# Expert coefficients applied to the outputs, and products of a constant tile in TensorE's idle stretches

## What was changed

The coefficients no longer scale the hidden blocks. Each expert's down products are summed in a pair of PSUM banks of its own (two pairs taken in turn in layer 0, three in layer 2); VectorE multiplies the finished pair by the expert's coefficients, and GpSimd adds the result to the sum in SBUF, for all experts but the first and the last. The last product is added by TensorE in the closing transposes, which are now matmuls with the identity, and which also take in the biases. The remainders of the hidden blocks are computed on VectorE in both stages, those of the weights on GpSimd in both; in layer 2, ScalarE rounds the hidden blocks. The routing is cut into five steps that VectorE does between jobs 0 and 5, the coefficients are turned behind job 8 (layer 0) or 6 (layer 2), and all eight rows are spread over the partitions by DMA. The exponentials of layer 0's router are powers on GpSimd. The scaling and rounding of layer 1's weights, which VectorE does between layer 0's jobs, starts at job 20 and is cut finer.

Apart from this, TensorE multiplies a 128x128 tile of ones by itself, 6 to 46 times in a row, at eleven places ahead of a wait; nothing reads the results.

```diff
-PIECE_AT = {0: [0, 1, 2, 3, 4, 5], 2: [0, 3]}
+PIECE_AT = {0: [0, 1, 2, 3, 4, 5], 2: [0, 2]}
+ROUTE_AT = {0: (0, 1, 2, 3, 5), 2: (0, 1, 2, 3, 5)}
+COEF_AT = {0: 8, 2: 6}
+TAKE_AT = {0: (12, 14, 14, 16), 2: (8, 9, 11, 12)}
...
+        def experts_taken(layer, j):
+
+            at, first = TAKE_AT[layer][0:2], TAKE_AT[layer][2:4]
+            return [(e, n) for e in range(E) for n in range(2) if j == (JOBS[layer] * e + at[n] if e else first[n])]
+
+        def sums(layer, e):
+
+            return (OB, MB)[e % 2] if layer == 0 else (OB, TP, MB)[e % 3]
 
...
+            experts(0, 2)
+            sp.wait_ge(scores_ready, N8)
+            for b in range(NB):
+                stack_keys(1, b)
             store_coefficients(0, 0)
-            spread_coefficients(0, 1)
-            for e in range(2, E):
+            for e in range(3):
                 spread_coefficients(0, e)
+            for e in range(3, E):
                 experts(0, e)
-                if e < 2 + NB:
-                    sp.wait_ge(scores_ready, N8)
-                    stack_keys(1, e - 2)
+                spread_coefficients(0, e)
...
-            m = moe[0]
-            for j in range(E * 8):
-
-                e, n = j // 8, j % 2
-                if j < 2:
-                    emptied(pool, f"cwB0.{n}")
-                elif e >= 1 and j % 8 == 0:
-                    pool.wait_ge(cw_loaded[e], 16)
-                pool.wait_ge(m["mixed"], j + 1)
-                if j >= 2:
-                    pool.wait_ge(m["lo"], j - 1)
-                nc.gpsimd.tensor_tensor(PT[:, j % 2, :], PR[:, j % 2, :], cwB[:, e, 512 * n:512 * n + 512],
-                                        ALU.mult).then_inc(m["scaled"], 1)
-                if e + 1 < E and j % 8 in PIECE_AT[0]:
-                    split_piece(e + 1, PIECE_AT[0].index(j % 8))
+                split_piece(0, 0, k)
+
+            def exponentials(n):
+
+                pool.wait_ge(router_in, n + 1)
+                nc.gpsimd.tensor_tensor(rw[:, 1, :], base[:], rw[:, 0, :], ALU.pow).then_inc(router_exp, 1)
+
+            def add_expert(layer, e, n):
+
+                m, half = moe[layer], xnT[:, 512 * n:512 * n + 512]
+                pool.wait_ge(m["weighed"], 2 * (e - 1) + n + 1)
+                pool.wait_ge(m["summed"], 2 * (e - 1) + n + 1)
+                nc.gpsimd.tensor_tensor(half, half, Sx[:, n, :], ALU.add).then_inc(m["summed"], 1)
+
+            pool.wait_ge(pool_consts, 8)
+            exponentials(0)
+            for k in range(PIECES[0]):
+                split_piece(0, 1, k)
+            for e in range(E):
+                if e + 2 < E:
+                    for k in range(PIECES[0]):
+                        split_piece(0, e + 2, k)
+                for n in range(2 if 0 < e < E - 1 else 0):
+                    add_expert(0, e, n)
...
             m = moe[2]
-            for j in range(E * 4):
-
-                pool.wait_ge(m["hi"], j + 1)
-                if j >= 4:
-                    pool.wait_ge(m["down"], j - 3)
-                hi, lo, rows = hidden2(j)
-                nc.gpsimd.tensor_tensor(lo, rows, hi.bitcast(F32), ALU.subtract).then_inc(m["lo"], 1)
+            for k in range(PIECES[2]):
+                split_piece(2, 0, k)
+            for e in range(1, 4):
+                for k in range(PIECES[2]):
+                    split_piece(2, e, k)
+            for e in range(1, E):
+                for k in range(PIECES[2]):
+                    if e + 3 < E:
+                        split_piece(2, e + 3, k)
+                    if e < E - 1:
+                        add_expert(2, e, k)
...
                     if j >= 1:
-                        act.wait_ge(m["scaled"], j)
+                        act.wait_ge(m["mixed"], j)
                         if j >= 3:
                             act.wait_ge(m["down"], j - 2)
-                        nc.scalar.activation(hh[:, (j - 1) % 2, :], PT[:, (j - 1) % 2, :], ACT.Copy) \
+                        nc.scalar.activation(hh[:, (j - 1) % 2, :], PR[:, (j - 1) % 2, :], ACT.Copy) \
                             .then_inc(m["hi"], 1)
+                    take_coefficients(0, j)
                     next_piece(0, j)
 
             def experts2():
 
                 m = moe[2]
-                for j in range(E * 4):
-                    e, c = j // 4, j // 2 % 2
-                    act.wait_ge(m["gate"], j + 1)
-                    if j >= 2:
-                        act.wait_ge(m["scaled"], j - 1)
-                    nc.scalar.activation(sg[:, j % 2, :], SC[j % 2], ACT.Gelu, bias=gb1[:, e, c:c + 1]) \
-                        .then_inc(m["act"], 1)
-                    if j == 1:
-                        first_coefficients(2)
+                for j in range(E * 4 + 1):
+                    if j < E * 4:
+                        e, c = j // 4, j // 2 % 2
+                        act.wait_ge(m["gate"], j + 1)
+                        if j >= 4:
+                            act.wait_ge(m["lo"], j - 3)
+                        nc.scalar.activation(hidden2(j)[2], SC[j % 2], ACT.Gelu, bias=gb1[:, e, c:c + 1]) \
+                            .then_inc(m["act"], 1)
+                    if j >= 1:
+                        hi, _, rows = hidden2(j - 1)
+                        act.wait_ge(m["act"], j)
+                        if j >= 5:
+                            act.wait_ge(m["down"], j - 4)
+                        nc.scalar.activation(hi, rows, ACT.Copy).then_inc(m["hi"], 1)
+                    take_coefficients(2, j)
                     next_piece(2, j)
-
-            def take_sums(layer):
-
-                for n in range(2):
-                    act.wait_ge(moe[layer]["down"], E * (8 if layer == 0 else 4) - 1 + n)
-                    nc.scalar.activation(xnT[:, 512 * n:512 * n + 512], OB[n], ACT.Copy) \
-                        .then_inc(moe[layer]["summed"], 1)
-
-            def router(n):
-                act.wait_ge(router_in, n + 1)
-                if n == 1:
-                    nc.scalar.activation(lg[:], lg[:], ACT.Exp).then_inc(router_exp, 1)
-                else:
-                    nc.scalar.activation(rw[:, 1, :], rw[:, 0, :], ACT.Exp).then_inc(router_exp, 1)
...
+            def weigh_expert(layer, j):
+
+                for e, n in experts_taken(layer, j):
+                    weigh(layer, e, n)
+
+            def weigh(layer, e, n):
+
+                m = moe[layer]
+                dve.wait_ge(m["down"], JOBS[layer] * (e + 1) - 1 + n)
+                if n == 0:
+                    dve.wait_ge(cw_loaded[e], 16 * (1 + layer // 2))
+                if e >= 2:
+                    dve.wait_ge(m["summed"], 2 * (e - 1) + n + 1)
+                first = e == 0
+                nc.vector.tensor_tensor(xnT[:, 512 * n:512 * n + 512] if first else Sx[:, n, :], sums(layer, e)[n],
+                                        cwB[:, e, 512 * n:512 * n + 512], ALU.mult) \
+                    .then_inc(m["summed" if first else "weighed"], 1)
 
             def experts0():
 
                 m = moe[0]
-                for j in range(E * 8 + 1):
+                for j in range(E * 8 + 9):
                     if j < E * 8:
                         e, c = j // 8, j // 2 % 4
                         dve.wait_ge(m["act"], j + 1)
                         dve.wait_ge(m["up"], j + 1)
                         if j >= 2:
-                            dve.wait_ge(m["scaled"], j - 1)
+                            dve.wait_ge(m["hi"], j - 1)
+                            dve.wait_ge(m["lo"], j - 1)
                         nc.vector.scalar_tensor_tensor(PR[:, j % 2, :], TP[j % 2], hb2[:, e, c:c + 1], sg[:, j % 2, :],
                                                        ALU.add, ALU.mult).then_inc(m["mixed"], 1)
                     quantize(j)
-                    if j >= 1:
+                    if 1 <= j <= E * 8:
                         dve.wait_ge(m["hi"], j)
                         if j >= 3:
                             dve.wait_ge(m["down"], j - 2)
                         k = (j - 1) % 2
-                        nc.vector.tensor_tensor(hl[:, k, :], PT[:, k, :], hh[:, k, :].bitcast(F32), ALU.subtract) \
+                        nc.vector.tensor_tensor(hl[:, k, :], PR[:, k, :], hh[:, k, :].bitcast(F32), ALU.subtract) \
                             .then_inc(m["lo"], 1)
-
-            def split_piece(e, k):
-
-                m, s, a = moe[2], e % 2, PIECE * k
-                dve.wait_ge(m["w_hi"], PIECES[2] * e + k + 1)
-                nc.vector.tensor_tensor(wl[:, s, a:a + PIECE], ring[:, s, a:a + PIECE],
-                                        wh[:, s, a:a + PIECE].bitcast(F32), ALU.subtract).then_inc(m["w_lo"], 1)
+                    route(0, "router0.0", br0, j)
+                    weigh_expert(0, j)
 
             def experts2():
 
                 m = moe[2]
-                for j in range(E * 4):
-                    e, n = j // 4, j % 2
-                    if j < 2:
-                        emptied(dve, f"cwB2.{n}")
```

(161 more changed lines are left out.)

15 lines of the change are left out of this document (3 added, 12 removed).

## The program it belongs to

```python
# layer 0
logits = xt @ Wr + br
pr, idx = jax.lax.top_k(logits, 2)
w = jax.nn.softmax(pr, axis=-1)
cw = jnp.einsum('tk,tke->te', w, onehot)
for e in range(8):                       # hidden width 512
    h = jax.nn.silu(xt @ W1[e] + b1[e]) * (xt @ W2[e] + b2[e])
    y = y + (h @ W3[e] + b3[e]) * cw[:, e:e + 1]
# layer 2
probs = jax.nn.softmax(x @ Wg + bg, axis=-1)
top1 = jnp.argmax(probs, axis=-1)
for e in range(8):                       # hidden width 256
    coef = jnp.where(top1 == e, probs[..., e], 0.0)[..., None]
    h = jax.nn.gelu(x @ W1[e] + b1[e], approximate=False)
    out = out + coef * (h @ W2[e] + b2[e])
```

## The kernel as it stood

| | before |
|---|---|
| median of three runs | 852.4 us (850.61 to 854.36) |
| profiled execution, its time | 847.66 us |
| span of that profile | 845.8 us |
| PE busy | 704.0 us (83%), 3938 matmuls |
| DVE busy | 598.4 us (71%) |
| ACT busy | 409.0 us (48%) |
| POOL busy | 331.2 us (39%) |
| mean granted TensorE clock | 0.909 of full speed |

### One profiled run, no edit

One profiled execution on the slowest core, in us unless ns is written; L12 is line 12 of the kernel. 1 busy time (PEld: TensorE's weight loads), 2 busy tenths in 40 slices (PEclk: granted clock), 3 DMA queues, 4 the chain that ended last, 5 costly groups with the idle time before them and its releaser, 6 DMA issues.

```text
span 845.8 us, 12642 instructions
## 1 busy us (share of the span) xinstructions
PE 704.0 (83%) x3938; PEld 536.2 (63%) x3938; DVE 598.4 (71%) x1664; ACT 409.0 (48%) x858; POOL 331.2 (39%) x336
## 2 busy tenths in 40 slices
PE   4878997898889998533799977877979999999993
PEld 2667997666667675411699965544327777777772
DVE  6445788578887775767899967998752266666674
ACT  3556774455555654331466624333553344555530
POOL 2213222397789971101000004776352234444321
PEclk9988999799999998865699988999995599999996
DMA  4997996363311000001500024200400000000000
GB/s 148 281 288 229 298 297 194 85 186 91 90 64 38 0 14 12 1 0 32 144 1 2 1 73 147 76 25 1 100 0 1 1 1 4 4 5 5 4 4 6
DMA packets 45180, 62.47 MB, mean 74 GB/s; under 512 B 6178, under 2 KB 26746, under 8 KB 43962
## 3 DMA queue, kind: packets, MB, share of 16 engines
q1 hardware_dynamic: 45114, 61.67, 24.3%
HBM read 43.24 MB, written 16.32 MB: 70 GB/s over the span
## 4 chain that ended last, share of the span: by engine, by line
PE 50%; DVE 17%; POOL 10%; issue 9%; ACT 3%; POOLq 0%; DVEq 0%; ACTq 0%
PE ps L1649 8%; PE ps L1677 8%; PE ps L1669 7%; POOL PT L635 4%; PE ps L1638 4%; POOL hl_more L657 3%; POOL hl L657 2%; PE ps L1768 2%; PE ps L1640 2%; PE ps L1639 2%; PE ps L1770 2%; PE ps L1769 2%; DVE PR L1301 2%; DVE hl L1309 2%; DVE PT L1114 2%
## 5 line engine op out<-in xcount | busy, mean ns | idle before, releaser
L734 ACT ACTIVATE PR<-Sx,smin 128x256 f32<-128x256 f32 (+1 forms) x264 | 102.3, 447 | 58.4 <-DVE smin L1099 56.8
L1649 PE MATMUL ps<-in_front,PR 128*128 128x128 f32 x656 | 110.9, 295 | 2.0 <-ACT PR L734 2.0
L1669 PE MATMUL ps<-v,PT 128*128 128x96 f32 x768 | 105.1, 282 | 6.6 <-DVE PT L1114 6.4
L635 POOL TENSOR_TENSOR PT<-PR,arenaA 128x512 f32<-128x512 f32 x64 | 94.1, 1477 | 37.4 <-DVE PR L1301 34.9
L1669 PEld LDWEIGHTS ps<-v,PT 128*128 128x128 f32 x768 | 98.3, 200 | 10.1 <-DVE PT L1114 9.9
L1649 PEld LDWEIGHTS ps<-in_front,PR 128*128 128x128 f32 x656 | 78.1, 150 | 30.3 <-issue 25.4
L1309 DVE TENSOR_TENSOR hl<-PT,hh 128x512 fp32r<-128x512 f32 x64 | 68.8, 1074 | 36.4 <-ACT hh L852 30.4
L1114 DVE COPY PT<-ps 128x512 f32<-128x512 f32 x132 | 90.4, 685 | 5.7 <-PE ps L1649 5.3
L734 ACT ACTIVATE PR<-ps,smin 128x512 f32<-128x512 f32 x64 | 43.9, 687 | 97.6 <-DVE smin L1105 70.6
L1105 DVE TENSOR_REDUCE smin<-ps 128x1 f32<-128x512 f32 x64 | 43.3, 678 | 65.3 <-PE ps L1640 65.3
L587 POOL TENSOR_TENSOR rstd<-veps,mhalf 128x4 f32<-128x4 f32 x16 | 16.4, 1026 | 156.4 <-DVE veps L1035 156.4
(11 more groups left out here) (311 smaller groups left out, 1517.5 us busy)
## 6 DMA issues: line engine op xcount, KB each, us to landing
relpos<-arenaB SPq DMA_DIRECT2D x48, 256.0 KB, 4.5
arenaB<-relpos SPq DMA_DIRECT2D x48, 256.0 KB, 4.2
arenaA<-cwd SPq DMA_DIRECT2D x14, 512.0 KB, 5.2
ring<-in_f_dram SPq DMA_DIRECT2D x24, 256.0 KB, 3.8
arenaA<-qpd SPq DMA_DIRECT2D x24, 192.0 KB
arenaA<-kpd SPq DMA_DIRECT2D x24, 192.0 KB
ring<-in_g_dram SPq DMA_DIRECT2D x16, 128.0 KB, 2.2
qpd<-ring SPq DMA_DIRECT2D x8, 192.0 KB, 2.7
```

Of the source, the lines that this page charges most:

```text
L635: nc.gpsimd.tensor_tensor(PT[:, j % 2, :], PR[:, j % 2, :], cwB[:, e, 512 * n:512 * n + 512], ALU.mult).then_inc(m["scaled"], 1)
L734: ins = nc.scalar.activation(PR[:, u % 2, k * w:(k + 1) * w], src[:, k * w:(k + 1) * w], ACT.Exp, bias=smin[:, u % 2, k:k + 1], scale=-1.0)
L1649: ins = nc.tensor.transpose(TP[u % 2][:, P * k:P * k + P], PR[:, u % 2, P * k:P * k + P], ident[:])
L1669: ins = nc.tensor.matmul(OB[grp % 2][:, 9 * hh:9 * hh + WIDE], pt, v9[:, a:a + WIDE], start=(jt == 0), stop=(jt == last))
```

## Measured

Run time went down by 4.6%.

The kernel after takes 811.15 us (median of four runs, 809.83 to 818.44) against 851.5 us before on the same chip: ratio 0.954, interval 0.949 to 0.960, so 4.6% faster, some 40 us. The profiled execution is the slowest of the four, 818.44 us with a span of 816.5 us; before it was 847.66 us with 845.8 us, so the two traces differ by 29 us; some 5 of the 7 us between this execution and the median are found in one place further down.

What follows compares the result with a forecast made beforehand. It took both expert stages to be bound by the chain between gate and down, not TensorE. Gains of 25 (layer 0), 16 (layer 2), 13 (layer 3) and 6 us elsewhere sum to 60: 792 us, range 774 to 818.

Steps and rivals of the forecast that it cites:

- the likeliest case: Whole kernel: 792 us predicted, with a chance of 0.96 of being faster by over 0.5%.
- The pace of layer 0's jobs: Layer 0's experts: without GpSimd's product 2.2 us a job, 25 us less after the closing sum's cost.
- Layer 2's jobs: Layer 2's experts: about 1.6 us a job set by ScalarE, 16 us less; routing 3 us, mostly in the stage sums.
- its sentence on the other side: Expert stages: late coefficients through DRAM and VectorE-GpSimd contention leave no gain, constant products delay work: 860 us; slower 0.02.
- The closing sum: End of layer 0's expert stage: 3 us more, already taken off the 25 us; none named for layer 2.
- Layer 3: Start of layer 3's attention: constant products fill pauses of 2.0 and 1.5 us and keep the clock up, 13 us less.
- The other stretches: Turns ahead of the experts, at 0.50 from 504 to 510 us, and layer 1's feed-forward: 6 us less together.

## Review

### Why the time was in the range and 19 us above the likeliest case

**Main cause.** The kernel became 4.6% faster (851.5 to 811.15 us) for two reasons that add up. Layer 3's attention does not start at half the clock any more: with only 15 constant products in two pauses, the kernel before went from 848.0 to 830.9 us, and its 40 us at a granted clock of 0.50 were gone. And the expert jobs run near TensorE's own pace, with GpSimd's product in no job any more: with the coefficients moved and no constant products it went from 848.0 to 835.5 us. That run moves the engines of the remainders and the routing too; that GpSimd's product was the weightiest of these is read from the trace and not tested by itself. Of what the jobs gave, two thirds went back in the closing sums, the products that add up the experts at the end of a stage, and this is why 40 us were gained and not 60. By the traces, from the router's products to the last down product layer 0 went from 171.1 to 145.4 us and layer 2 from 83.6 to 65.3 us, 44 us less; from there to the end of the closing sum layer 0 went from 1.7 to 14.0 us and layer 2 from 1.4 to 17.8 us, 29 us more (in three other kernels with this sum layer 0's took 9.3 us, and it would be 24 us more).

**The sum, term by term.** The prediction added up 25 us in layer 0, 16 in layer 2 with its routing, 13 in layer 3 and 6 elsewhere. The two traces differ by 13.3 in layer 0, 1.9 in layer 2, 15.6 in layer 3 and 1.6 between the expert stages, less 3.1 us that were lost ahead of layer 0's router: 29.3 us. That the time fell inside a range of 44 us says little of the terms: the gain of either expert stage was put far too large.

**The pace of layer 0's jobs: held.** The prediction had layer 0 bound by GpSimd's product and VectorE's remainder, and 2.2 us a job after. Its 64 jobs take 142 us from the first expert product at 157.4 us, 2.22 us each, where TensorE's nine products need 2.07. VectorE's remainder fell from a mean of 1.07 to 0.87 us; one at a time it still takes between 0.68 and 1.78 us. In the middle of the stage (187 to 296 us) the 15 of 51 that took 1.1 us or more all lay beside a GpSimd instruction, and all 17 with none beside them took 0.68 to 0.69 us. The Trainium skill, in "GPSIMD Engine Reference", Key points, says that GpSimd shares its SBUF interfaces with VectorE and contends with instructions of two SBUF inputs. The trace agrees, as this remainder is such an instruction, though 19 others beside GpSimd took no more than 0.73 us.

**Layer 2's jobs: the bound was wrong, the gain about right.** The prediction gave 1.6 us a job, bound by ScalarE, though its two terms for it (0.69 and 0.63 us) come to less than TensorE's 1.38. From 532 to 552 us 86 matmuls pass, 14.3 jobs of six, 1.40 us each: that is TensorE's own pace; ScalarE is busy 17.9 of the 20 us. Part of this was lost at the start, where the clock stood at 0.64 from 490 to 509 us, and at the fifth expert, whose weights came behind four coefficient rows spread over the partitions. With these weights fetched ahead of the coefficients the stage took 75.8 us instead of 83.1; some 5 us of that lie at the fifth expert, and 1.8 at the start of the stage, where the clock came back sooner in that execution. The prediction had named that traffic only in its sentence on the other side, and had the coefficients late, not the weights. The jobs and the routing together still gave 18.3 us, where 16 to 19 were expected.

**The closing sum: the step that failed most.** It was put at 3 us in layer 0 and at nothing in layer 2. It measured 12.3 us more than before in layer 0 (7.6 in three other kernels with this sum) and 16.4 in layer 2. It has three parts. First, 24 pairs of matmul records instead of 8 transposes, with a weight load for each: 8.3 to 8.5 us at full clock. Second, the sum is in SBUF, so TensorE waits for VectorE's last products and GpSimd's last additions, 3.0 us in layer 2. Third, the clock falls at that pause, and the same products take 14.8 us. With 13 constant products in layer 2's pause (and 4 in layer 0's) layer 2's sum took 8.3 us, layer 3's first eight projections took 7.4 instead of 9.6 us, and the kernel took 802.1 us (0.944 of before, against 0.954). The Trainium skill, in "TensorE: Matmul & The Clock Gate", What's actually happening, has the clock set by how busy the engine has lately been, at 1.2 GHz or 2.4 GHz. The trace agrees: the closing sum behind the pause of 3.0 us was at 0.50, and at 1.00 with the pause filled. The 40 us at 0.50 in layer 3's attention before, with TensorE busy throughout, do not follow from that alone, and why they lasted so long stays open.

**Layer 3: held, a little undersized.** The prediction put 13 us on it. It is 15.6 us in the trace of the kernel after, and 18.0 us with the 15 products alone. The difference is in the projections ahead of the attention, which after layer 2's closing sum begin at half the clock (9.6 us for the first eight instead of 7.4).

**The other stretches: mostly failed.** They were to give 6 us. Between the two expert stages 1.6 us were gained, and 3.4 in the kernel before with the constant products alone. The granted clock in the stretch from layer 1's feed-forward to the next attention went from 0.65 to 0.97, and the time from the row scales ahead of the feed-forward to those ahead of the next attention only from 54.6 to 53.0 us (52.1 with the constant products alone): there TensorE waits for VectorE and ScalarE (11.2, 8.6 and 7.7 us at a time before), and its clock is off the path. Ahead of the routers 14 products fill 3.3 us of the pause, but four pauses of 0.3 to 0.9 us follow between the transposes, and the clock has fallen all the same by the router's products: 0.56 from 490 to 494 us. With all the constant products alone the ratio was 0.971, with layer 3's alone 0.977, and the intervals of the two overlap.

**A stretch that was not in the sum.** Seventeen of the constant products stand in the first 20 us of the program. In the four kernels that have them the granted clock from 20 to 40 us was 0.50 to 0.67, and in the three without them 0.81 to 1.00; the stretch up to layer 0's router took 151.8 to 154.0 us with them and 150.9 to 151.8 without. No run takes out these 17 alone, so that they lower the clock there is not shown.

**The profiled execution.** In it the clock fell also within layer 0's closing sum, at about 303 us, and the products of the sum took 13.1 us; in the three other kernels with this sum they took 8.5 us. That is 5 of the 7 us by which the profiled execution is above the median of the kernel after. Why it falls in one execution and not in another stays open.

### What to carry to other kernels

Moving a factor from every block to every sum pays by the pace of the blocks, but ask who closes the sum: add up its products, its chain over the engines and the clock at which it will run, and fill the pause in front of it where TensorE's work follows. Constant products paid here only where the stretch behind the pause is bound by TensorE; read that from what the engine waits for in that stretch and not from its clock. A transfer that is wanted soon goes ahead of bulk transfers that have time.

### What the runs showed of the hardware

- Two pauses of 2.0 and 1.5 us with six products between them were enough to halve the clock, and it then stayed at 0.50 for 40 us while TensorE was busy throughout; 15 small products in these pauses avoided all of it.
- Products of constants did not hold the clock over what came behind them: after 3.3 us of them, transposes with pauses of 0.3 to 0.9 us followed, and the 16 products of eight columns then took 3.4 to 3.6 us, as in the kernel before.
- The weights of one expert in layer 2, issued right behind four transfers of 512 KB, took 6.1 us to land, against a median of 2.2 us for such transfers of 128 KB in the kernel before.
- The same 24 groups of closing products took 8.3 us at a granted clock of 1.00 and 14.8 us at 0.50; one filled pause of 3.0 us made the difference.
